# Maxima of the first batch in paired quarters, two query jobs with swapped operands, one key placement on another queue

**Profile.** How to read it: one execution, slowest core, us unless ns; L and a number is a source line. 1 busy time by engine, 2 the same in 40 slices (tenths; PEclk the granted TensorE clock), 3 DMA queues, 4 the chain that set the end, 5 groups by cost and what they waited for, 6 DMA issues and landing times.

```text
span 263.1 us, 4289 instructions; the slowest of 8 cores (258.6 to 263.1 us)
## 1 busy us (share of the span) xinstructions
PE 245.4 (93%) x1683; PEld 139.4 (53%) x1683; DVE 162.7 (62%) x263; ACT 124.4 (47%) x246; POOL 107.4 (41%) x68
## 2 busy tenths in 40 slices
PE   7599899999999999999999999999997898789895
PEld 3486554544443444444446544655876486365443
DVE  0146479657649787687873966878454736563253
ACT  1015442684466645575442765645523563343330
POOL 9001128959960899119999510000042006003232
PEclk9856999999999999999999999999999999998888
DMA  7999998696001000199700000000000000000001
GB/s 187 253 314 300 317 299 170 167 287 156 2 1 31 2 0 2 26 284 314 233 2 0 0 2 1 0 2 1 0 2 0 0 2 0 0 2 0 1 0 40
DMA packets 8379, 22.40 MB, mean 85 GB/s; under 512 B 2384, under 2 KB 3928, under 8 KB 7720
## 3 DMA queue, kind: packets, MB, share of 16 engines
q1 hardware_dynamic: 8360, 22.14, 29.8%
HBM read 19.48 MB, written 0.26 MB: 75 GB/s over the span
## 4 chain that ended last, share of the span: by engine, by line
PE 83%; DMA 6%; ACT 4%; DVE 4%; issue 1%; SPq 1%; DVEq 0%
PE v_bank L1509 13%; PE s_bank L1488 9%; PE s_bank L1494 8%; PE m_bank L1458 6%; PE v_bank L1523 4%; DMA shared<-in_qk 4%; PE m_bank L1775 4%; PE w_bank L1554 2%; DMA keys<-keys 2%; PE m_bank L1461 2%; PE m_bank L1374 1%; PE m_bank L1679 1%; PE m_bank L1360 1%; PE w_bank L1543 1%; PE w_bank L1700 1%; PE m_bank L1700 1%
## 5 line engine op out<-in xcount | busy, mean ns | idle before, releaser
L1040 DVE TENSOR_REDUCE maxes<-m_bank 128x1 f32<-128x801 f32 (+1 forms) x64 | 61.7, 986 | 26.3 <-PE m_bank L1458 21.7
L707 POOL TENSOR_TENSOR shared<-shared 128x1024 f32<-128x1024 f32 x24 | 57.0, 2377 | 27.2 <-ACT shared L842 24.2
L842 ACT ACTIVATE shared<-s_bank 128x512 f32<-128x512 f32 (+1 forms) x78 | 45.5, 597 | 39.3 <-PE s_bank L1494 39.3
L1488 PE MATMUL s_bank<-q_both,keys 128*64 128x512 f16 (+1 forms) x200 | 40.4, 385 | 0.8 <-ACT shared L844 0.5
L1509 PE MATMUL v_bank<-shared,kv_area 128*64 128x512 f32 (+1 forms) x156 | 40.1, 593 | 0.0
L1494 PE MATMUL s_bank<-q_shift,keys 65*64 65x512 f16 (+1 forms) x200 | 39.9, 381 | 0.0
L717 POOL TENSOR_TENSOR x_res<-x_res,turned_area 128x256 f32<-128x256 f32 x4 | 3.8, 952 | 80.4 <-DVE queries_area L210 80.4
L1458 PE MATMUL m_bank<-keys,q_both 128*64 128x512 f16 x192 | 24.4, 334 | 0.0
L1488 PEld LDWEIGHTS s_bank<-q_both,keys 128*64 128x64 f16 (+1 forms) x200 | 11.6, 108 | 24.2 <-issue 10.9
L1092 DVE TENSOR_TENSOR shared<-shared 128x512 f32<-128x512 f32 (+1 forms) x24 | 16.5, 689 | 6.5 <-ACT shared L844 5.5
L1494 PEld LDWEIGHTS s_bank<-q_shift,keys 65*64 65x64 f16 (+1 forms) x200 | 11.7, 109 | 13.5 <-issue 10.7
(11 more groups left out here) (305 smaller groups left out, 388.4 us busy)
## 6 DMA issues: line engine op xcount, KB each, us to landing
wo<-in_wo SPq DMA_DIRECT2D x2, 2048.0 KB, 9.9
shared<-in_qk SPq DMA_DIRECT2D x4, 576.0 KB, 7.8
shared<-in_wq SPq DMA_DIRECT2D x4, 512.0 KB, 15.0
rope<-in_w SPq DMA_DIRECT2D x2, 1024.0 KB, 9.8
rope<-in_experts SPq DMA_DIRECT2D x1, 2048.0 KB, 17.0
rope<-in_ctx SPq DMA_DIRECT2D x4, 384.0 KB
q_both<-q_hi SPq DMA_DIRECT2D x8, 128.0 KB, 5.6
keys<-keys SPq DMA_DIRECT2D x4, 200.1 KB, 2.7
```

Source lines behind the costliest of these rows:

```text
L707: pool.tensor_tensor(sums[b % 2][:, :, :], before[:, :, :], probs[k % RING][:, :, :], ALU.add).then_inc(sum_added[b % 2], 1)
L842: act.activation(probs[k % RING][0:rows(t), half, :], s_bank[u % 2][0:rows(t), :], ACT.Exp).then_inc(exp_done, 1)
L1040: dve.tensor_reduce(maxes[:, g, part:part + 1], m_bank[k][:, 0:end - first], AX.X, ALU.max).then_inc(max_taken, 1)
L1488: pe.matmul(part, k_both[b][:, keys_at], unit_queries(q_both, b, u), start=True, stop=False)
```

**Old kernel.**

- Time, median of 3: 263.64 us (263.58 to 263.92)
- Profiled execution's own time: 264.91 us
- Its span on the slowest core (core 3): 263.1 us; all cores 258.6 to 263.1
- Busy: TensorE, VectorE, ScalarE, GpSimd: 245.4, 162.7, 124.4, 107.4 us
- TensorE busy in 30 to 36 and 36 to 42 us: 4.96 and 5.79 of 6 us
- VectorE busy in the same stretches: 4.07 and 4.59 of 6 us
- Busy share of the DMA engines in 18 to 42 us: 0.96 to 0.98

**Reference program.**

```python
q_hk = (hidden_q @ Wq.T).reshape(b, s, H, K)
q_big = jnp.einsum('bshk,hkq->bshq', q_hk, w_kc_q)
kv_rope = kv_c * cos[None] + _rotate_half(kv_c) * sin[None]
q_r = jnp.einsum('bshq,hqr->bhsr', q_big, W_qr)
k_r = jnp.einsum('bld,hdr->bhlr', kv_rope, W_kr)
scores = jnp.einsum('bhsr,bhlr->bhsl', q_r, k_r)
attn = jax.nn.softmax(scores, axis=-1)
ctx_c = jnp.einsum('bhsl,bld->bhsd', attn, kv_rope)
```

**Modification.** Batch 0's maxima are taken in quarters of the keys, 32 matmuls in 16 pairs, each matmul with a bank of its own out of four. Twelve of the pairs have one matmul on either half of the partitions; the first two pairs read the upper half alone (quarters 0 to 3 of one group), the last two the lower half alone. VectorE reduces 32 banks instead of 16 areas, and `maxes` holds four numbers per row. A pair waits until the pair two before it has been reduced. Query jobs 2 and 3 have their operands swapped, so that their output is already turned: eight matmuls of 64 columns with 128x128 weights, instead of four of 256 columns with 128x64 weights; their turn jobs and one ScalarE copy of each are gone. The key placement of batch 0 is issued by ScalarE behind its first query copy, no longer by SyncE between two weight loads.

```diff
+KEY_QUARTERS = ((0, 401), (401, 801), (801, 1201), (1201, 1601))
...
-         ("max", 2), ("job", 3), ("max", 3), ("turn_job", 2), ("max", 4), ("turn_job", 3), ("max", 5), ("queries", 2), ("max", 6), ("max", 7),
+         ("max", 2), ("job", 3), ("max", 3), ("max", 4), ("max", 5), ("queries", 2), ("max", 6), ("max", 7),
...
+TURNED_JOBS = 2
...
+def first_items(j):
+    if j < 2:
+        return [(1, 0, 2 * j + k) for k in range(2)]
+    if j < MAXES - 2:
+        pair, part = divmod(j - 2, 4)
+        return [(0, pair, part), (1, pair + 1, part)]
+    return [(0, QT // 2 - 1, 2 * (j - MAXES + 2) + k) for k in range(2)]
...
+        def place_keys(engine, n):
+            engine.wait_ge(keys_copied, turned_parts(n))
+            engine.dma_start(k_one[n][0:DC, 0:L], k_both[n][DC:P, 0:L]).then_inc(keys_placed, 16)
...
-            place_keys(0)
             sp.dma_start(wo[:, :, :], a["wo"]).then_inc(out_weights_in, 16)
...
             query_copy(0)
+            place_keys(act, 0)
             query_copy(1)
-            job(TO_QUERY + 2)
-            job(TO_QUERY + 3)
             copy_to_query(2)
             copy_to_query(3)
...
+            def take_first(j):
+                for k, (r, pair, part) in enumerate(first_items(j)):
+                    first, end = KEY_QUARTERS[part]
+                    dve.wait_ge(max_ready, 2 * j + k + 1)
+                    g = pair + r * (QT // 2)
+                    dve.tensor_reduce(maxes[:, g, part:part + 1], bank[(2 * j + k) % 4][:, 0:end - first], AX.X, ALU.max).then_inc(max_taken, 1)
...
-                take_max(0, i)
+                take_first(i)
...
+                for c in range(2):
+                    for i in range(2):
+                        for e in range(2):
+                            at = P * (2 * c + i) + DC * e
+                            last = pe.matmul(bank[JOB_BANK[TO_QUERY + n]][:, at:at + DC], wq[:, 2 * (2 * n + i) + e, P * c:P * c + P],
+                                             kc_kr[:, HH * e + 2 * n + i, :], start=True, stop=True)
                 last.then_inc(job_ready, 1)
...
+            def find_first(j):
+                if j == 0:
+                    pe.wait_ge(keys_copied, 1)
+                    pe.wait_ge(to_query_copied, 2)
+                if j == 2:
+                    pe.wait_ge(keys_placed, 16)
+                if j == 0 or j % 4 == 2:
+                    pe.wait_ge(query_high, min((j + 2) // 4 + 1, FILLS))
+                if j >= 2:
+                    pe.wait_ge(max_taken, 2 * j - 2)
+                for k, (r, pair, part) in enumerate(first_items(j)):
+                    first, end = KEY_QUARTERS[part]
+                    k_rows = k_one[0] if r == 0 else k_both[0]
+                    pe.matmul(bank[(2 * j + k) % 4][:, 0:end - first], q_hi[both_rows(r), pair, 0, :, :].rearrange("p a s -> p (a s)"),
+                              k_rows[both_rows(r), first:end], start=True, stop=True).then_inc(max_ready, 1)
```

More of the change, by code:

```diff
@@ L159, in last_adds, with max_item, maxes_until @@
     return ADDS * half + max(t, 1)
[L162 to L168, removed]
+def max_item(i):
+    return i // 4, i // 2 % 2, 1 - i % 2, 1 - i % 2
+def first_items(j):
[5 more added lines that the diff above has]
+    return [(0, QT // 2 - 1, 2 * (j - MAXES + 2) + k) for k in range(2)]
+def maxes_until(n):
+    return MAXES * (n + 1) if n > 0 else 0
 class Steps:
@@ L289, in bass_perceiver_two_layers @@
         mixed = sb("mixed", [P, HH, 2, S])
-        maxes = sb("maxes", [P, QT, 2])
+        maxes = sb("maxes", [P, QT, 4])
         neg_max = sb("neg_max", [P, QT], F16)
@@ L614, in load_wq @@
                 sp.dma_start(wq[:, heads, :], a["wq"][:, heads, :]).then_inc(wq_in[n], 16)
-            def place_keys(n):
-                sp.wait_ge(keys_copied, turned_parts(n))
-                sp.dma_start(k_one[n][0:DC, 0:L], k_both[n][DC:P, 0:L]).then_inc(keys_placed, 16)
             for n in range(4):
@@ L655, in _ @@
                     sp.dma_start(q_shift[0:DC, to_groups, :, :, :], q_lo[DC * e:DC * e + DC, groups, :, :, :]).then_inc(query_placed, 16)
-            place_keys(1)
+            place_keys(sp, 1)
             sp.wait_ge(job_ready, JOBS)
@@ L666, in _ @@
                 if b + 2 < B:
-                    place_keys(b + 2)
+                    place_keys(sp, b + 2)
                 if b == 1:
@@ L773, in _ @@
             DESTS += [kc_kr[:, HH * e:HH * e + HH, :] for e in range(2)]
-            DESTS += [query_rows[:, 2 * n:2 * n + 2, :] for n in range(FILLS)]
+            DESTS += [query_rows[:, 2 * n:2 * n + 2, :] for n in range(TURNED_JOBS)] + [None] * (FILLS - TURNED_JOBS)
             DESTS += [to_out[:, 2 * n:2 * n + 2, :] for n in range(FILLS)]
@@ L787, in copy_to_query @@
             def copy_to_query(n):
-                act.wait_ge(to_query_turned, n + 1)
+                act.wait_ge(job_ready, TO_QUERY + n + 1)
                 act.activation(to_query_of(n), bank[JOB_BANK[TO_QUERY + n]].rearrange("p (c m) -> p c m", c=2), ACT.Copy).then_inc(to_query_copied, 1)
@@ L1033, in take_max @@
             def take_max(n, i):
-                pair, part, r, k = max_item(n, i)
+                pair, part, r, k = max_item(i)
                 first, end = KEY_HALVES[part]
-                dve.wait_ge(max_ready, MAXES * n + i + 1)
+                dve.wait_ge(max_ready, maxes_until(n) + i + 1)
                 g = pair + r * (QT // 2)
                 dve.tensor_reduce(maxes[:, g, part:part + 1], m_bank[k][:, 0:end - first], AX.X, ALU.max).then_inc(max_taken, 1)
+            def take_first(j):
[4 more added lines that the diff above has]
+                    dve.tensor_reduce(maxes[:, g, part:part + 1], bank[(2 * j + k) % 4][:, 0:end - first], AX.X, ALU.max).then_inc(max_taken, 1)
             def shift(n):
-                dve.wait_ge(max_taken, MAXES * (n + 1))
+                dve.wait_ge(max_taken, maxes_until(n + 1))
                 if n > 0:
                     dve.wait_ge(shift_ready, n)
-                dve.tensor_reduce(neg_max[:, :], maxes[:, :, :], AX.X, ALU.max, negate=True).then_inc(shift_known, 1)
+                dve.tensor_reduce(neg_max[:, :], maxes[:, :, 0:2 if n > 0 else 4], AX.X, ALU.max, negate=True).then_inc(shift_known, 1)
             def invert(b, half):
@@ L1371, in query_job @@
                     pe.wait_ge(keys_copied, 1)
[L1372 to L1375, removed]
+                if n < TURNED_JOBS:
+                    for i in range(2):
+                        for e in range(2):
+                            last = pe.matmul(bank[JOB_BANK[TO_QUERY + n]][both_rows(e), D * i:D * i + D], kc_kr[:, HH * e + 2 * n + i, :],
+                                             wq[:, 2 * (2 * n + i) + e, :], start=True, stop=True)
+                    last.then_inc(job_ready, 1)
+                    return
+                for c in range(2):
+                    for i in range(2):
+                        for e in range(2):
+                            at = P * (2 * c + i) + DC * e
+                            last = pe.matmul(bank[JOB_BANK[TO_QUERY + n]][:, at:at + DC], wq[:, 2 * (2 * n + i) + e, P * c:P * c + P],
+                                             kc_kr[:, HH * e + 2 * n + i, :], start=True, stop=True)
                 last.then_inc(job_ready, 1)
@@ L1405, in out_job @@
                 pe.wait_ge(out_weights_in, 32)
-                pe.wait_ge(job_copied, TO_OUT + n - 1)
+                pe.wait_ge(job_copied, TO_OUT + n - 1 - (FILLS - TURNED_JOBS))
                 for i in range(2):
@@ L1435, in find_max @@
                     pe.wait_ge(keys_copied, turned_parts(n))
[L1436 to L1440, removed]
+                    pe.wait_ge(shift_copied, n)
+                    pe.wait_ge(query_placed, 16 * 12)
+                if i == 1:
                     pe.wait_ge(keys_placed, 16 * (n + 1))
[L1443 to L1451, removed]
+                pe.wait_ge(max_taken, maxes_until(n) + i - 1)
                 for col in range(0, end - first, BANK):
@@ L1454, in find_max @@
                     keys_at = slice(first + col, first + col + w)
[L1455 to L1462, removed]
+                    for c in range(2):
+                        last = pe.matmul(m_bank[k][both_rows(c), col:col + w], q_both[:, FILLS * r + pair, n, c, :], k_both[n][:, keys_at], start=True, stop=True)
                 last.then_inc(max_ready, 1)
@@ L1484, in score @@
                     pe.wait_ge(keys_copied, 2)
-                    pe.wait_ge(job_copied, JOBS)
+                    pe.wait_ge(job_copied, JOBS - (FILLS - TURNED_JOBS))
                 parts = [(out[both_rows(c), :], slice(P * t + DC * c, P * t + DC * c + DC)) for c in range(2)] if rows(t) == P else [(out, tile_keys)]
@@ L1811, in _ @@
                 if kind == "max":
-                    find_max(0, n)
+                    find_first(n)
                 elif kind == "out":
```

**Estimate beforehand.** Between 29 and 51 us the chain was taken to stay almost wholly on TensorE, trading maxima with VectorE; shift rows near 49.3 instead of 51.37 us gain about 2.0 us, giving 261.6 us, 8 times in 10 between 259.9 and 263.2.

**Outcome.** Run time went up by 4.8%.

The kernel takes 275.58 us after the change (median of 4 runs, 275.47 to 276.33) against 263.63 before: 12 us slower. The ratio over the runs is put at 1.0475 with a 95% interval of 1.0452 to 1.0499; the two medians divide to 1.045. The forecast was 261.6 us. The profiled execution took 276.33 us; its slowest core, core 3 again, has a span of 274.4 us. All eight cores are longer: 268.2 to 274.4 us, where they were 258.6 to 263.1.

What follows compares the result with a forecast made beforehand.

Steps and rivals of the forecast that it cites:

- The key placement was assumed to land at about 32 us: Input to the walk through TensorE's list: the placed keys at about 32 us; the placement had taken 5.26 us before.
- the way to the other side: Second weight load competes with key placement: 8 us from issue near 28.6, third pair stalls until 36.6, about 266 us; slower 0.09.
- The walk through TensorE's list: From the maxima to the shift rows: start near 49.3 us instead of 51.37, a gain of about 2.0 us.
- The single sizes: In the maxima: a pair of quarters about 0.25 to 0.3 us on TensorE, a 401-column reduction about 0.49 on VectorE.
- the 2 to 2.5 of the forecast: Maxima on TensorE: 16 pairs of quarters take some 2 to 2.5 us less than the sixteen items.
- short waits at the query products: In the walk through TensorE's list: short waits at job 3 and the query products, given no size.
- The swapped jobs: Query jobs 2 and 3 on TensorE: 1.0 us each before, put at 1.0 to 2.0 us, since weight loads weigh more.
- The two turn jobs of 0.59 us: On TensorE before the shift rows: two turns of 0.59 us go, counted among what gets cheaper.
- a gain or a loss of this stretch reaches the end: Behind the start of the shift rows TensorE is nearly always busy, so what the 29 to 51 us stretch gains the end should gain.

**Why the prediction was wrong.**

The main cause of the loss is the place of one DMA. With the key placement of the first batch moved from SyncE to ScalarE and nothing else, the kernel before goes from 263.06 to 275.4 us; with that one step undone, the changed kernel goes from 275.58 to 265.7. On SyncE the placement's wait had also held back the 2 MB load of wo and the context of the last two batches. Without it these were issued some 10 us earlier, at 17.44 us, and the placement found them in the DMA engines: 9.3 to 11.9 us from issue to landing on the eight cores, where it had taken 3.1 to 5.8. That ScalarE's queue is not at fault is shown by holding wo back until the first query copy: the same issue by ScalarE then landed in 2.6 to 3.3 us, and the kernel took 265.54 us. Which of the loads counts, wo or the context behind it, no run separates.

**The key placement was assumed to land at about 32 us.** This is the step that failed: on the slowest core it landed at 40.81 us. The forecast's own figures, an issue near 28.6 and 5.26 us to landing, already gave 33.9. The mechanism that came, the second weight load competing with the placement, was named as the way to the other side, with 8 us for the transfer and 266 us for the kernel, and all outcomes on the slower side got a chance of 0.09. The traces before already showed the DMA engines 0.96 to 0.98 busy from 18 to 42 us. SyncE's wait also kept the next 2 MB back, and the diff removed that wait. What looked like a removed wait was an order of priority. The Trainium skill's page "DMA: Bandwidth & Descriptors", section "Issuing engines are not separate DMA queues", says that transfers started by different engines run on the same 16 engines and interleave; the trace agrees, with 831 packets of one queue and 80 of the other between 30 and 41 us.

**That way was priced without the clock.** The 266 us counted the later landing and let the rest of the stretch run as before. On the slowest core the third maximum came 15.00 us behind the first turn job instead of 8.34, 6.7 us more. From there to the shift rows it took 25.11 us instead of 18.60, 6.5 us more, and 6.1 of those are the clock: the same order of work takes 19.02 us on cores whose clock stays at 1.00, in three other runs. The clock was 1.00 until TensorE's wait of 7.01 us and 0.50 from 42 to 54 us; a query product went from 1.99 to 3.78 us. Filling the wait with work that nothing reads separated the two: on three cores the clock stayed, the stretch took 19.02 us and the spans were 265.1 to 265.6 us, with the placement still late. On a fourth the wait was filled to its end and the clock fell all the same (20.61 us for the stretch), so a long wait is not the only thing behind which it falls.

**The walk through TensorE's list gained 2.0 us with the placement on time.** This failed too, on several terms. The single sizes were right: 0.50 us for a reduction against 0.49 forecast, 0.28 us for a pair against 0.25 to 0.3. But a pair is that short only with one matmul on either half of the partitions, and four of the sixteen have both on the same half; the first two of these took 0.86 us together. Added up from TensorE's rows without the waits, the maxima took 6.3 us before and 5.0 in quarters: 1.3 us less, not the 2 to 2.5 of the forecast.

New waits took most of that back. A pair joins the newest query group with the one before it, so the third and the seventh pair wait 0.73 and 0.69 us for ScalarE's copy, where the items before the change had other work between product and use. The forecast spoke of short waits at the query products, without a size. With the quarters alone (the placement and the query jobs as before) the kernel took 263.28 us against 262.91, no difference. From the third maximum on, TensorE's work on the maxima fell by 1.25 us and its waits grew from 0.21 to 1.20 us, so that this stretch shrank by only 0.24 us (18.36 for 18.60); the new wait ahead of it falls together with the wait for the placement.

The swapped jobs, put at 1.0 to 2.0 us, took 1.9 to 2.0, the upper end. The two turn jobs of 0.59 us that they made needless were counted as a gain, but with them gone the sixth pair waits 0.97 us for VectorE's reductions. Adding the swap to the quarters moved the kernel from a ratio of 1.0009 to one of 1.010. At full clock it costs 0.71 us up to the third maximum (8.73 for 8.02 on the quickest cores) and 0.66 behind it (19.02 for 18.36); on three of eight cores the clock also fell to 0.72 in 36 to 42 us, which cost another 1.6 us there. Why it fell on these three and not on the five others with the same work was not settled.

**That a gain or a loss of this stretch reaches the end** held. On six of the eight cores the span grew by what the shift rows moved, to within 0.1 us. On the slowest core the shift rows came 14.66 us later (66.03 for 51.37), about 1.5 us of it from a later first turn job, and the span grew by only 11.3; on one other core it also grew by 3.4 us less. On these two the clock of the profiled execution before had fallen to 0.81 near the end, from 240 us on; after the change it was 1.00 there.

The losses do not add: the placement alone has a ratio of 1.047, the rest 1.010, both together 1.0475. Where the placement is late, a longer job or a wait for a copy ahead of it costs nothing: from the first turn job to the third maximum the cores took 13.46 to 15.85 us with the new work and 13.31 to 15.91 without.

**What to carry to other kernels.**

A wait in a DMA queue is also an order: before a small transfer on the critical path is moved to another queue, list what its wait had kept from being issued, and keep the large loads behind it (here one wait on SyncE ahead of wo was worth 10 to 12 us). When a change can lengthen a wait of TensorE, price the work behind it at half clock as well as the wait itself (here 6.1 us of clock behind 6.7 us of delay). When reordered items let a product be used at once, look for the copy between product and use, and when jobs are taken out between them, for the wait that comes up in their place (here 0.97 us on VectorE).

**What the runs showed of the hardware.**

The placement that was issued while the other queue was full also began late. Of its 80 packets, issued at 29.45 us, none is recorded until after 33 us; 75 lie between 33 and 38 us, and the last between 40 and 41. The DMA queues of the kernel after, in the stretches 31 to 33 (one line), 33 to 35 and 39 to 41 us (two lines each):

```profile
q1 hardware_dynamic: 102, 0.79, 113.7%
...
q1 hardware_dynamic: 46, 0.56, 80.7%
q10 hardware_dynamic: 28, 0.09, 12.1%
...
q1 hardware_dynamic: 254, 0.43, 81.5%
q10 hardware_dynamic: 3, 0.00, 0.6%
```

Swapping the operands of this fp32 product so that the weights are 128x128 and only 64 columns move made it longer, 1.89 us for 1.08. The weight loads (PEld) of the first swapped job are busy for 1.9 us (sixteen of them), as long as the job itself; that they set its pace is likely, but no run varied them alone.

```profile
L1405 PEld LDWEIGHTS s_bank<-out_area,shared 128*128 128x128 f32 x16 | 1.9, 192 | 0.1
L1405 PE MATMUL s_bank<-out_area,shared 128*128 128x64 f32 x16 | 1.9, 272 | 0.0
```

These are groups of the kernel after by form: busy us, mean ns of one, idle before.
